# Graph network on one core: radial layer 0 in row groups, one norm chain, long one-hot compares, a reordered attention front

## The edit

The first radial layer reads its 16 input rows from four places 32 partitions apart, one for each block, with the weights repeated beside each. The second norm starts from the unscaled `hn`, and both roots are asked for in one chain. The 64 one-hots, 54 on VectorE and 10 on GpSimd, become four VectorE compares of 128x2048. Radial layer 1 comes before the transposes; `split_hid` of the four blocks is spread over the attention; the first four `paths` chunks come after the values product; the matmuls of the heads alternate between partitions 0 to 63 and 64 to 127. The loads of `w1` and `w2` are interleaved, three quarters of `w1` no longer wait for the splits.

```diff
-T_V, T_SOFT, T_ATTN, T_PROJ, T_NORM2, T_MLP, T_NORM3, T_LIFT = 4, 8, 9, 11, 19, 21, 26, 28
-POOL_OH = 10
+T_SOFT, T_ATTN, T_PROJ, T_NORM2, T_MLP, T_NORM3, T_LIFT = 8, 9, 11, 19, 21, 26, 28
+OH_STEP = EC // 2
...
-        feat_wm1 = at("feat_wm1", o_w1, [2 * RB, SB * HALF + 128], f32)
-        hid = [at(f"hid{i}", o_w1 + 4 * (SB * HALF + 128) + i * 4 * SB * HALF, [128, SB, HALF], f32) for i in range(2)]
+        feat_wm1 = at("feat_wm1", o_w1, [128, HALF + 128], f32)
+        o_hid = (o_w1 + 3 * 4 * DB * 512, o_w1 + 4 * (HALF + 128))
+        hid = [at(f"hid{i}", o_hid[i], [128, SB, HALF], f32) for i in range(2)]
...
             sp.wait_ge(rad_mm, 12)
-            sp.wait_ge(split_ready, 2 * SB)
             for j in range(4):
+                if j == 3:
+                    sp.wait_ge(split_ready, 2 * SB)
                 sp.dma_start(w1[:, j, :, :], w1_d[:, j, :, :]).then_inc(in_w1[j], 16)
-            sp.wait_ge(counts_mm, 1)
-            for j in range(4):
+                if j == 0:
+                    sp.wait_ge(counts_mm, 1)
                 sp.dma_start(w2[:, 4 * j:4 * j + 4, :], w2_d[:, 4 * j:4 * j + 4, :]).then_inc(in_w2[j], 16)
...
             root(1)
-            root(2)
-
-            pool.wait_ge(idx_cast, 1)
-            for c in range(EC - POOL_OH, EC):
-                pool.tensor_scalar(ohd[:, c, :], iota_row[:, :], end_f[:, 1, c:c + 1], None,
-                                   ALU.is_equal).then_inc(onehots_pool, 1)
-
-            pool.wait_ge(h_ready, 1)
+            root(2, rstd_z, ve_z)
+
+            pool.wait_ge(h_ready, 2)
...
             radial(0)
+            radial(1)
             act.wait_ge(in_cols, 16)
             act.wait_ge(hT_ready, 1)
             xn_out(C_LN1W, C_LN1B)
-            radial(1)
             radial(2)
...
-            tpw_out(range(0, 1))
...
-            tpw_out(range(1, T_SOFT))
+            tpw_out(range(0, T_SOFT))
...
+            def first_norms():
 
                 link(dve.bn_stats(stats[:, 0, :], xs[:, :]))
                 stat(1)
                 link(dve.tensor_scalar(hn[:, :], xs[:, :], mv[:, 0:1], 0.0, ALU.subtract, ALU.max))
-                dve.wait_ge(rstd_ready, n)
-                ins = dve.tensor_scalar(hn[:, :], hn[:, :], rstd[:, :], None, ALU.mult)
-                ins.then_inc(h_ready, 1)
+                link(dve.bn_stats(stats[:, 1, :], hn[:, :]))
+                link(dve.bn_aggr(mv_z[:, :], stats[:, 1, :]))
+                dve.wait_ge(var_ready, 1)
+                dve.scalar_tensor_tensor(out=ve_z[:, :], in0=ve[:, :], scalar=EPS, in1=mv_z[:, 1:2],
+                                         op0=ALU.mult, op1=ALU.add).then_inc(var_ready, 1)
+                dve.wait_ge(rstd_ready, 2)
+                dve.tensor_scalar(zn[:, :], hn[:, :], mv_z[:, 0:1], rstd_z[:, :], ALU.subtract, ALU.mult)\
+                   .then_inc(h_ready, 1)
+                dve.tensor_scalar(hn[:, :], hn[:, :], rstd[:, :], None, ALU.mult).then_inc(h_ready, 1)
...
-            onehot(0, ohs, range(12))
...
-            onehot(0, ohs, range(12, EC))
-            onehot(1, ohd, range(EC - POOL_OH))
-
-
-            for s in range(SB):
+            for c in range(0, EC, OH_STEP):
+                for k, t in ((0, ohs), (1, ohd)):
+                    dve.tensor_tensor(t[:, c:c + OH_STEP, :],
+                                      iota_rb[:, :].unsqueeze(1).broadcast_to([128, OH_STEP, 128]),
+                                      end_f[:, k, c:c + OH_STEP].unsqueeze(2).broadcast_to([128, OH_STEP, 128]),
+                                      ALU.is_equal).then_inc(onehots, 1)
+
+            def split_hid(s):
...
+            dve.wait_ge(in_w4, 16)
+            link(dve.tensor_copy(w4hi[:, :], w4[:, :]))
+            dve.tensor_tensor(w4lo[:, :], w4[:, :], w4hi[:, :], ALU.subtract).then_inc(w4_split, 1)
...
-            tpw_out(range(0, T_SOFT))
+            split_hid(0)
...
+            tpw_out(range(0, T_SOFT))
+            split_hid(1)
...
+            split_hid(2)
...
+            split_hid(3)
...
-                        pe.matmul(P[4 + s][:, :], feat_wm1[:, SB * HALF:], feat_wm1[:, s * HALF:(s + 1) * HALF],
+                        rows = slice(32 * s, 32 * s + 2 * RB)
+                        pe.matmul(P[4 + s][:, :], feat_wm1[rows, HALF:], feat_wm1[rows, 0:HALF],
...
+                    if c % SBC == 0:
+                        pe.wait_ge(split_ready, 2 * s + 2)
...
-            pe.wait_ge(consts_ready, 4)
-            pe.wait_ge(h_ready, 2)
-            transposes(blocks(zn), 4, two_banks, hT_ready)
             pe.wait_ge(in_wm, 16)
             radial(1)
+            pe.wait_ge(consts_ready, 4)
+            pe.wait_ge(h_ready, 1)
+            transposes(blocks(zn), 4, two_banks, hT_ready)
             radial(2)
...
-            pe.wait_ge(onehots, 2 * EC - POOL_OH)
-            pe.wait_ge(onehots_pool, POOL_OH)
             for c in range(EC):
+                if c % OH_STEP == 0:
+                    pe.wait_ge(onehots, 2 * (c // OH_STEP + 1))
...
-            for g in range(2):
-                rows = slice(64 * g, 64 * g + 64)
-                for b in range(4):
+            for b in range(4):
+                for g in range(2):
+                    rows = slice(64 * g, 64 * g + 64)
                     last = pe.matmul(P[2 + g][:, b * 128:(b + 1) * 128], qkT[rows, b, :], qkT[rows, 4 + b, :],
                                      start=True, stop=True)
-                last.then_inc(scores_mm, 1)
-            pe.wait_ge(w4_split, 1)
-            pe.wait_ge(split_ready, 2 * SB)
-            paths(range(0, T_V))
+                    if b == 3:
+                        last.then_inc(scores_mm, 1)
             pe.wait_ge(in_wv, 16)
             for j in range(DB):
                 last = pe.matmul(P[0][:, :], hT[:, j, :], wv[:, j, :], start=j == 0, stop=j == DB - 1)
             last.then_inc(v_mm, 1)
-            paths(range(T_V, T_SOFT))
+            pe.wait_ge(w4_split, 1)
+            paths(range(0, T_SOFT))
...
-                if g == 0:
-                    pe.wait_ge(probT_dve, 1)
-                else:
-                    pe.wait_ge(probT_act, 1)
-                for b in range(4):
+            pe.wait_ge(probT_dve, 1)
+            pe.wait_ge(probT_act, 1)
+            for b in range(4):
+                for g in range(2):
```

More of the change, by code:

```diff
@@ L182, in gnn_stack @@
         rstd = sb("rstd", [128, 1], f32)
+        mv_z = sb("mv_z", [128, 2], f32)
+        ve_z = sb("ve_z", [128, 1], f32)
+        rstd_z = sb("rstd_z", [128, 1], f32)
         vn = sb("vn", [128, D], f32)
@@ L213, in gnn_stack @@
         hi_ready, tpw_mm, tpw_act, tpw_dve = sem("hi_ready"), sem("tpw_mm"), sem("tpw_act"), sem("tpw_dve")
-        onehots_pool = sem("onehots_pool")
         onehots, counts_mm, counts_ready = sem("onehots"), sem("counts_mm"), sem("counts_ready")
@@ L316, in _, with root @@
                                base=0, pattern=[[-1, 128]], channel_multiplier=1).then_inc(consts_ready, 1)
-            def root(n):
+            def root(n, dst=rstd, var=ve):
                 pool.wait_ge(var_ready, n)
-                pool.tensor_tensor(rstd[:, :], ve[:, :], neghalf[:, :], ALU.pow).then_inc(rstd_ready, 1)
+                pool.tensor_tensor(dst[:, :], var[:, :], neghalf[:, :], ALU.pow).then_inc(rstd_ready, 1)
             pool.wait_ge(consts_ready, 4)
             root(1)
-            root(2)
-            pool.wait_ge(idx_cast, 1)
-            for c in range(EC - POOL_OH, EC):
-                pool.tensor_scalar(ohd[:, c, :], iota_row[:, :], end_f[:, 1, c:c + 1], None,
-                                   ALU.is_equal).then_inc(onehots_pool, 1)
-            pool.wait_ge(h_ready, 1)
+            root(2, rstd_z, ve_z)
+            pool.wait_ge(h_ready, 2)
             pool.wait_ge(in_brow, 16)
@@ L544, in stat @@
                 dve.tensor_scalar(ve[:, :], mv[:, 1:2], EPS, None, ALU.add).then_inc(var_ready, 1)
-            def relu_norm(n):
+            def first_norms():
                 link(dve.bn_stats(stats[:, 0, :], xs[:, :]))
@@ L601, in _ @@
             dve.wait_ge(in_x, 16)
-            relu_norm(1)
-            dve.wait_ge(h_ready, 1)
-            affine_norm(hn[:, :], 2)
+            first_norms()
             dve.wait_ge(consts_ready, 4)
@@ L624, in _ @@
             link(dve.tensor_scalar(y0s[:, :], cols[:, C_Y:C_Y + 4 * EC:4], PATH_SCALE, None, ALU.mult))
-            dve.wait_ge(in_w4, 16)
-            link(dve.tensor_copy(w4hi[:, :], w4[:, :]))
-            dve.tensor_tensor(w4lo[:, :], w4[:, :], w4hi[:, :], ALU.subtract).then_inc(w4_split, 1)
-            onehot(0, ohs, range(12, EC))
-            onehot(1, ohd, range(EC - POOL_OH))
-            for s in range(SB):
+            for c in range(0, EC, OH_STEP):
[5 more added lines that the diff above has]
+            def split_hid(s):
                 h = hid[0][:, s, :]
@@ L1126, in twice, with in_quadrants @@
         return t
+    def in_quadrants(f, w):
+        t = np.zeros((SB, 32, HALF + 128), f.dtype)
```

(7 more changed lines are left out.)

## The computation

```python
h = jnp.maximum(_layernorm(x), 0.0)
# layer 0, inputs h
xn = layer_norm(h, ln1_w, ln1_b)
q, k, v = jnp.split(xn @ w_in.T + b_in, 3, axis=-1)       # 8 heads of 64
scores = einsum('hqd,hkd->hqk', q, k) / sqrt(64) + add_mask # mask from the edge list and the diagonal
o = softmax(scores) @ v
h1 = h + o @ w_out.T + b_out
x = x + h1 + relu(layer_norm(h1) @ w1.T + b1) @ w2.T + b2
# layer 1, radial network of the 4096 edges
r = edge_attr_8
for W in (W_mlp1, W_mlp2, W_mlp3):
    r = SILU_2MOM * silu(r @ W / sqrt(W.shape[0]))
tpw = r @ W_mlp4 / sqrt(64)                               # path weights of each edge
# then gather by src, weigh by tpw and edge_attr_4, add up by dst; layers 2 and 3
```

## Where the time went without the edit

| what | before |
|---|---|
| time, median of 3 runs (lowest to highest) | 190.86 us (190.67 to 191.17) |
| span of the profiled execution | 187.9 us |
| TensorE busy | 171.4 us (91%) |
| VectorE busy | 143.0 us (76%) |
| ScalarE busy | 119.7 us (64%) |
| GpSimd busy | 110.9 us (59%) |
| HBM read | 21.27 MB |

### One profiled run, no edit

The page is one execution under the profiler, slowest core; times in us unless marked ns, Lnnn a source line. Parts: engine busy times, 40 slices in busy tenths (PEclk is TensorE's granted clock), DMA queues, the critical chain, the costliest instruction groups (busy, mean ns, idle before and its releaser), DMA issues. The chain is left out here.

```text
span 187.9 us, 3375 instructions
## 1 busy us (share of the span) xinstructions
PE 171.4 (91%) x937; PEld 129.5 (69%) x939; DVE 143.0 (76%) x392; ACT 119.7 (64%) x308; POOL 110.9 (59%) x132
## 2 busy tenths in 40 slices
PE   7999996999989999994679699999999998699994
PEld 2344795767669999983547477777777766389962
DVE  0699998922397988770789899999999975796351
ACT  2345880756379777665298599999999951077300
POOL 2179200000099999999959599999997770730010
PEclk9958999699999999999699999999999999999998
DMA  6999204999940000060000000099200000000001
GB/s 112 423 411 405 54 3 129 424 424 429 417 192 2 0 3 0 0 228 0 0 0 2 0 0 0 14 356 425 101 0 0 3 0 0 0 3 2 0 0 56
DMA packets 4011, 21.70 MB, mean 115 GB/s; under 512 B 717, under 2 KB 1485, under 8 KB 2062
## 3 DMA queue, kind: packets, MB, share of 16 engines
q1 hardware_dynamic: 3822, 21.26, 29.1%
q10 hardware_dynamic: 176, 0.27, 0.6%
HBM read 21.27 MB, written 0.26 MB: 115 GB/s over the span
## 5 line engine op out<-in xcount | busy, mean ns | idle before, releaser
L369 POOL TENSOR_TENSOR ac_lo<-prod,ac_hi 128x512 fp32r<-128x512 f32 x32 | 41.0, 1282 | 10.4 <-ACT ac_hi L480 10.4
L321 POOL TENSOR_TENSOR rstd<-ve,neghalf 128x1 f32<-128x1 f32 x6 | 3.8, 634 | 57.6 <-DVE ve L544 57.6
L474 ACT ACTIVATE ysel<-oh,cols 128x128 f32 (+1 forms) x96 | 31.3, 393 | 0.0
L1009 PE MATMUL bank<-ysel,prod 128*128 128x384 f32 x64 | 26.0, 487 | 1.9 <-DVE prod L749 1.9
L402 ACT ACTIVATE tpw<-bank 128x512 f32<-128x512 f32 x29 | 15.5, 612 | 18.6 <-PE bank L858 18.6
L345 POOL TENSOR_SCALAR oh<-iota_row,end_f 128x128 fp32r<-128x128 f32 x32 | 26.7, 852 | 0.0
L480 ACT ACTIVATE ac_hi<-prod 128x512 fp32r<-128x512 f32 x32 | 20.1, 628 | 5.5 <-DVE prod L746 3.9
L352 POOL TENSOR_SCALAR gsel<-src_i,iota_p 128x128 fp32r<-128x128 int32 x32 | 19.9, 630 | 0.0
L857 PE MATMUL bank<-w4hi,stk 128*128 128x512 f32 x32 | 15.6, 486 | 4.3 <-DVE tpw L591 4.3
L1011 PEld LDWEIGHTS bank<-oh,prod 128*128 128x128 f32 x64 | 12.1, 189 | 8.5
L746 DVE TENSOR_TENSOR prod<-bank,tpw 128x384 f32<-128x384 f32 x32 | 17.4, 543 | 0.0
(11 more groups left out here) (172 smaller groups left out, 421.6 us busy)
## 6 DMA issues: line engine op xcount, KB each, us to landing
w<-in_w SPq DMA_DIRECT2D x8, 1024.0 KB, 11.9
l2w<-in_l2w SPq DMA_DIRECT2D x2, 2048.0 KB, 9.8
wqk<-in_wqk SPq DMA_DIRECT2D x1, 2048.0 KB, 9.0
src_i<-in_srow SPq DMA_DIRECT2D x2, 1024.0 KB, 13.3
wv<-in_wv SPq DMA_DIRECT2D x1, 1024.0 KB, 11.1
wout<-in_wout SPq DMA_DIRECT2D x1, 1024.0 KB, 14.5
brow<-in_brow SPq DMA_DIRECT2D x1, 768.0 KB, 12.5
xs<-in_x SPq DMA_DIRECT2D x1, 256.0 KB, 4.7
```

The source lines that it names most:

```text
L369: pool.tensor_tensor(ac_lo[b][:, :], prod[b][:, 1:5, :].rearrange("p q u -> p (q u)"), ac_hi[b][:, :], ALU.subtract).then_inc(ac_left, 1)
L474: last = act.activation(ysel[k][:, m, :], one, ACT.Copy, scale=y_of(c, m + 1))
L1009: pe.matmul(P[7][:, 0:384], p[:, 0, :], ysel[k][:, :, :].rearrange("p m n -> p (m n)"), start=first, stop=last, skip_group_check=True)
```

## Measured

The edit saved 3.1% of the run time.

The changed kernel took 184.67 us (184.59 to 185.29) beside 190.88 us for the kernel before, which is the median with one more run of it; the ratio is 0.9691 with a 95% interval of 0.9655 to 0.9727. In an execution that was both timed and profiled, the span is 1.8 us shorter than the time (182.8 and 184.59), and not 3 us, as was said of the kernel before: its profiled execution of 187.9 us was itself some 1.2 us shorter than its timed ones, as an estimate (190.86 - 1.8 - 187.9).

The account below looks back on a forecast made before the run. The prediction took TensorE to bound the front before the attention's projection. Savings of 6.5 us plus 2 us of clock, less 2.5 us of new waits, gave 6 us; it forecast 184.6 us, range 181.3 to 188.0.

Parts of the forecast that it names:

- GpSimd's queue hands the gain on: From the attention's projection on, GpSimd works without a pause, so time gained before it moves everything behind one for one.
- The MLP kept its room: Third root, behind the edge loop's start: it reaches VectorE after 5.56 us of waiting, so the MLP has some 6 us spare.
- TensorE sets the pace ahead of the projection: Front of the kernel, before the attention's projection: TensorE is nearly always busy and bounds the time there.
- 3.2 us for the row groups: Radial layer 0 on TensorE: of its 4.26 us about 3.2 goes if the four row groups run at once.
- the idle 1.71 us: TensorE ahead of the scores, while VectorE still finished its splits: this idle time should go.
- The heads: Scores and values product on TensorE: if the two halves overlap, 0.8 us of the scores and about as much of the product.
- The clock: Two stretches at granted clock 0.76 cost 3.4 and 1.7 us; 2 us comes back, as shorter idle time holds the clock.
- The new waits: 2.5 us lost: first path chunks wait for a split behind the score maxima, their banks for ScalarE, busy with exponentials.
- The compares: Four long VectorE compares: under 3 us each, 9 to 11 us in all, ready about when queries and keys end.
- The rival that gave 193 us: Compares at half rate, 5 to 6 us each, start softmax some 9 us later; slower by over 0.3% had chance 0.09.

## Looking back

### Why the prediction was right in the sum and wrong in a step

The time came out as forecast (184.6 forecast, 184.67 measured), but not by the terms of its sum, and that they came to the same total is luck. The sum itself was 6 us, which from 190.86 gives 184.9.

**What carried the gain.** The main cause is the new order of VectorE's queue, together with a front on TensorE that is short enough to use it. Before the change VectorE made its 54 one-hots and all eight splits of the radial output before it took up queries and keys, so the scores could not start before 31.25 us; the splits alone took 5.7 us of this queue, from 24.17 to 29.91 us in the kernel before:

```profile
24.17 0.69 DVE L636 TENSOR_TENSOR stk<-hid,stk 64x512 fp32r<-64x512 f32 x1
...
29.91 1.29 DVE L644 TENSOR_TENSOR qkT<-bank,cols 128x512 f32<-128x512 f32 x2
```

From its first work on `x` (5.41 us) to those scores no wait of VectorE for TensorE stands in that trace; it was busy for 24.06 of 25.84 us. With the splits put back into that place, and all else as changed, the kernel was as slow as before (ratio 1.0026, 0.998 to 1.0072), with TensorE waiting 6.68 us ahead of the scores and the second root 4.87 us later; the low clock around the end of that wait has a part in this (scores and projection to the values together 2.07 us longer). The radial layer in four row groups is the other half: without it the changed kernel's second root came 3.31 us later, of which up to 0.85 may be a later start of TensorE, and it took 187.01 us. Alone in the old kernel it was worth nothing (ratio 1.0007, 0.9962 to 1.0052). Neither part explains the 6.1 us of the front by itself: without the row groups the kernel kept a part of the gain (ratio 0.9874, 0.9807 to 0.9941), and without the new place of the splits none that its time shows.

**That GpSimd's queue hands the gain on: right.** The root of the second norm started 6.11 us earlier and the root of the third reached VectorE 6.16 us earlier, behind an unchanged wait of 5.56 us. The MLP kept its room: its variance was made at 76.46 us, 6.8 us ahead of the start of that root.

**That TensorE sets the pace ahead of the projection: this is the step that failed.** The prediction booked 3.2 us for the row groups as if they lay on the path by themselves, and saw VectorE only behind the idle 1.71 us. The size was right (layer 0 went from 4.26 to 1.14 us), the place was not: at the scores both queues came in nearly together, VectorE last. In the old order, the row groups alone only made TensorE wait for VectorE: 3.27 us ahead of the transposes, where it had no wait before, and 2.73 us ahead of the scores instead of 1.71. That they did count in the full change is because the splits had left VectorE's queue, and because VectorE's compares stand behind the transposes, which moved with them: VectorE waits 2.50 us for the transposes in the changed kernel, and with layer 0 put back it had no work from 10 to 16 us. On what makes layer 0 short, the Trainium skill (TensorEngine Tiling (Array Packing), Key Properties) says that tiles of the array operate independently and can run their weight loads and matmuls in parallel; the trace agrees, with 1.14 us for the four row groups where one after the other took 3.81 us in the changed kernel.

**The heads: the term was too large.** It counted 1.6 us for the scores and the product of probabilities and values. Both became shorter, by 0.55 and 0.49 us, and with the heads' matmuls back in their old order only 0.43 us was lost. VectorE comes to the scores at 26.78 us, after the edge counts, and they had ended by then, so their end was not the last thing waited for.

**The clock: the term was too small, and its reason was not borne out.** Two stretches at a granted clock of 0.76 were thought to give 2 us back, because a shorter idle time would hold the clock. They went altogether: from the first radial matmul to the projection the granted clock rose from 0.87 to 1.00. Of the 7.55 us by which TensorE's busy time fell there, layer 0 is 3.12 and the heads are 1.04; what is left, 3.4 us, is the clock's, as an estimate by difference. 2.7 us of it lie in radial layers 1 and 2 with the transposes, which took 7.38 us instead of 10.05 for the same matmuls. But TensorE's idle time did not get shorter, it rose from 1.79 to 3.73 us. What the engine did before the clock fell differs from run to run: in the old kernel it ran 16-row matmuls from 6 to 10 us without a pause, and the clock was 0.51 from 10 to 16 us; with the row groups alone in the old kernel it was busy for 0.73 of those 4 us, and the clock was 0.72; in the changed kernel it was busy for 3.24 of them, and the clock stayed at 1.00. With the splits put back it was 0.50 around the end of the 6.68 us wait. Why the clock stayed up in the changed kernel is open. The two windows of the kernel before:

```profile
6.00:10.00 4.00, 4.00 (x9) 1.40 (x8) 2.64 (x9) 1.79 (x3) 1.20 (x2) 0.88 0.97 414
10.00:16.00 6.00, 5.92 (x11) 2.94 (x11) 5.86 (x26) 2.60 (x5) 5.28 (x8) 0.51 1.01 418
```

**The new waits: the term was too small.** The idle 1.71 us ahead of the scores was to go, and it went: the scores follow the edge counts with 0.13 us between them. Against it 2.5 us of new waits were counted; TensorE's idle time up to the projection, nearly all of it new, is 3.7 us. The largest piece is 1.82 us of the first path chunk behind its split, as said.

**The compares: right in size, with one thing missing.** Forecast were 9 to 11 us for the four, although the 0.73 us for 128x512 that it started from gives 11.7 (sixteen times 0.73); they took 11.3. Alone one takes 2.28 us; the last two took 3.36 and 3.35, beside GpSimd's two additions. With 64 short compares in place of the four long ones the second root came 1.22 us later, so the long form is a small part. The rival that gave 193 us needed 5 to 6 us for each and did not happen.

In TensorE's own time the forecast read 3.2 (row groups) + 1.7 (idle) + 1.6 (heads) + 2 (clock) - 2.5 (new waits) = 6.0 us; measured were 3.1 + 1.8 + 1.0 + 3.4 - 3.7 and 0.5 of an earlier start, 6.1 us. So oversized heads and undersized waits were made good by a clock term that was too small and by the earlier start; and the whole sum could count only because VectorE's queue had been shortened, for which it has no term beyond that idle time.

What stays open: the single chain of norms, radial layer 1 ahead of the transposes, the projection to the values ahead of the path chunks, and the order of the loads were not undone one by one. The first two may well matter: they stand where TensorE waited 3.27 us with the row groups alone. Nor is all of the start the change's: in the old kernel's trace `x` was there late (first root at 6.67 us, against 5.86 to 6.13 in all others, one with the old input layout among them), which puts up to 0.8 us of the 6.1 in doubt.

### What to carry to other kernels

When two engines come to the same point nearly together, shortening one is worth only the time until the other arrives: look at what releases the wait at the next joint instruction, and price the two shortenings together. Work whose result is needed late, like the splits here, should not stand in an in-order queue ahead of work that another engine waits for. Moved behind it, three of the four pairs of splits lay in time in which VectorE would have waited anyway, and the fourth cost a wait of 1.82 us. Undo each part from the new kernel as well as adding it to the old one: the row groups, the place of the splits, the long compares and the order of the heads lost 3.31, 4.87, 1.22 and 0.43 us when each was undone, together more than the 6.11 us of the whole, and the row groups alone gained nothing.

### What the runs showed of the hardware that was not expected

VectorE and GpSimd hold each other up, and how depends on the form of the instruction. A long compare took 2.28 us alone and 3.36 beside GpSimd's additions, and those took 2.27 and 3.32 us instead of 1.29 and 1.26 in the kernel before. The rows look like taking turns: the first addition ends at 18.19 us, 1.13 us behind the second compare; the third compare at 20.34, 2.15 behind that addition; the second addition at 21.47, 1.13 behind that compare; the fourth compare at 23.61, 2.14 behind that addition. Each of these distances is a little less than what the instruction takes alone. With layer 0 put back, only one compare met an addition, and it too ended 2.15 us behind it (18.17 to 20.32). With short compares GpSimd's additions kept their length (1.27 and 1.26 us), and VectorE alone paid: sixteen took 4.80 us instead of 2.69. The Trainium skill (GPSIMD Engine Reference, Specifications) says that the two share their SBUF interfaces, with contention where a VectorE instruction has two SBUF inputs or runs in a two-port mode; the long compare has two SBUF inputs, and its rows agree.

The input of radial layer 0 grew from 136 to 320 KB, over 128 partitions instead of 16, and landed about as soon: 4.1 to 4.4 us after its issue in six traces of the new layout, 4.4 and 3.8 us in two of the old. Its first matmul started at 5.19 to 5.56 us with the new layout and at 6.07 and 6.41 us with the old one, but there the warm-up ahead of it ran longer, 4.96 and 5.30 us instead of 4.08 to 4.45; why is not shown.

The stretch from the variance of the norm behind the edge loop to the end of the last copy took 24.8 to 24.9 us in four of the eight profiled executions and 25.9 to 26.1 us in the other four. The granted clock goes with it, 1.00 in the four short ones and 0.81 in the four long ones over 9 us of that stretch; the row of one of each, first in the kernel with the old order of heads, then in the changed one:

```profile
154.30:163.30 9.00, 6.74 (x50) 5.35 (x49) 7.60 (x16) 3.40 (x11) 4.83 (x4) 1.00 0.01 2
```

```profile
153.80:162.80 9.00, 6.85 (x41) 5.65 (x39) 7.19 (x15) 2.38 (x8) 4.83 (x4) 0.81 0.01 2
```

The trace of the kernel before has the short stretch and that of the changed kernel the long one. That is why the span of the profiled execution fell by 5.1 us where the front gained 6.1.
